# A twelve-block decoder: loads regrouped, constants prepared elsewhere, a cheaper last mixture, and the gated attention's keys made earlier

## The diff under test

- The epsilon of a layernorm is added by the aggregate: a third group of statistics, set once, carries it, and "variance plus epsilon" goes. The gated attention's two normalizations in a row become one with adjusted epsilon and gain.
- The seven small loads become one array, laid out for all partitions in DRAM, and are issued ahead of the context. The constants come in two parts; identity and window arrive as bf16 bits, with no copy on the chip. Dummy matmuls at the start go from 20 to 10.
- Output biases of six blocks leave TensorE (three-row bf16 matmuls) and are added to x by GpSimd.
- In two attentions the masked copies of the keys are made by ScalarE in four pieces, not by VectorE in one.
- The samples' mean comes as a 36th column of the one-hot matrix, not from a second reduction.
- The gated attention's keys and values of the context are made inside the block L1_ffn, through bank 3.
- The last mixture uses ScalarE's Silu, which leaves one VectorE operation a step, not two; its router works on logits with one top-8, and a tanh gives the two weights.
- `TURNS` and `HUMS` are new for all engines.

```diff
-    dve.wait_ge(*at("moments", r + 1))
-    nc.vector.tensor_scalar(z.ve, z.mv[:, 1:2], EPS, None, ALU.add).then_inc(z.sem["vareps"], 1)
+    for z in streams:   # once, at the start
+        nc.vector.memset(z.st[:, 6:8], 0.0)
+        nc.vector.memset(z.st[:, 8:9], EPS_GROUP)
...
-            sp.dma_start(consts[:, :], io["consts"]).then_inc(consts_in, 16)
-            sp.dma_start(cols[:, :], io["cols"]).then_inc(small_in, 16)
+            sp.dma_start(consts[:, 0:FIRST_CONSTS], io["consts"][:, 0:FIRST_CONSTS]).then_inc(first_in, 16)
+            sp.dma_start(consts[:, FIRST_CONSTS:NCONST], io["consts"][:, FIRST_CONSTS:NCONST]).then_inc(consts_in, 16)
+            sp.dma_start(cols[:, :], io["cols"]).then_inc(cols_in, 16)
...
+            sp.dma_start(small[:, :], io["small"]).then_inc(small_in, 16)
             sp.dma_start(ctxT_all[:, :], io["ctxT"]).then_inc(ctx_in, 16)
...
-            sp.dma_start(ln2_gain_bias[:, 0, :], io["ln2_g"].partition_broadcast(128)).then_inc(small_in, 16)
-            sp.dma_start(ln2_gain_bias[:, 1, :], io["ln2_b"].partition_broadcast(128)).then_inc(small_in, 16)
-            sp.dma_start(pad_words[:, :], io["pad"].partition_broadcast(128)).then_inc(small_in, 16)
-            sp.dma_start(amask[:, :], io["amask"]).then_inc(small_in, 16)
-            sp.dma_start(gate[:, 0:1], io["gate"].partition_broadcast(128)).then_inc(small_in, 16)
-            sp.dma_start(idx_i[:, :], io["idx"].partition_broadcast(128)).then_inc(small_in, 16)
+            sp.dma_start(wide_bias[:, :], io["wide_bias"].partition_broadcast(128)).then_inc(bias_in, 16)
...
-            bias_pe(y, c.pre + "_bo")
...
+            nc.gpsimd.tensor_tensor(z.xs, z.x, wide_bias[:, a:a + n], ALU.add).then_inc(z.sem["xs_ready"], 1)
...
+            if c.kind == "rope":
+                act.wait_ge(*at("rope", 3))
+                for j in range(HQ):
+                    nc.scalar.mul(z.kTx[:, j, :], z.kT, heads4[:, j:j + 1]).then_inc(z.sem["k_ready"], 1)
+                    yield
...
-                nc.vector.tensor_tensor(z.kTx, own4(z.kT), heads4.unsqueeze(2).broadcast_to([128, HQ, S]),
-                                        ALU.mult).then_inc(z.sem["k_ready"], 1)
...
+        def context_pe(pe, at, z, n):
+            if n:
+                pe.wait_ge(*at("c_ready", n + 1))
+            if n < 2:
+                for b in range(4 * n, 4 * n + 4):
+                    ins = nc.tensor.matmul(z.bank[3][:, (b % 4) * SC:(b % 4 + 1) * SC], w128("L2x_wkv", b), z.ctxT,
+                                           start=True, stop=True)
+            else:
+                a = 1024 + (n - 2) * 512
+                ins = nc.tensor.matmul(z.bank[3][0:SC, :], z.ctxT, w("L2x_wkv", a, a + 512), start=True, stop=True)
+            ins.then_inc(z.sem["c_psum"], 1)
+
+        def context_act(act, at, z, n):
+            act.wait_ge(*at("c_psum", n + 2))
...
+            if n < 2:
+                nc.scalar.copy(z.kT8[:, 4 * n:4 * n + 4, :].rearrange("p b k -> p (b k)"),
+                               z.bank[3][:, 0:4 * SC]).then_inc(z.sem["c_ready"], 1)
+            else:
+                a = (n - 2) * 512
+                nc.scalar.copy(z.v8[0:SC, a:a + 512], z.bank[3][0:SC, :]).then_inc(z.sem["c_ready"], 1)
...
             for blk in range(3):
                 yield from hums(z, 1, 2)
                 l1_linear_pe(pe, at, z, z.xnT, 2 * blk, 2 * blk + 1)
                 yield
-                yield from hums(z, 2, 6)
-                flip_pe(pe, at, z, z.xm, blk + 2, bank=3)
+                context_pe(pe, at, z, blk + 1)
+                yield
+                yield from hums(z, 2, 5)
+                flip_pe(pe, at, z, z.xm, blk + 2)
...
-            for n, op in ((0, ALU.max), (1, ALU.add)):
-                nc.vector.tensor_reduce(k.red[:, n, :].rearrange("p (b j) -> p b j", b=QUARTERS), scores, AX.X,
-                                        op).then_inc(z.sem["smp_red"], 1)
-                yield
+            nc.vector.tensor_reduce(top, scores[:, :, :, 0:NSAMP], AX.X, ALU.max).then_inc(z.sem["smp_red"], 1)
+            yield
...
-            normed_dve(dve, at, z, z.x, z.xn)
-            dve.wait_ge(*at("xn_ready", 1))
-            stats_dve(dve, at, z, z.xn, 1)
-            yield
-            normed_dve(dve, at, z, z.xn, z.xm, 1)
+            normed_dve(dve, at, z, z.x, z.xm)
...
-                    nc.scalar.activation(z.sg[:, j % 2, :], gate_ps, ACT.Tanh, scale=0.5).then_inc(z.sem["sg_ready"], 1)
+                    nc.scalar.activation(z.sg[:, j % 2, :], gate_ps, ACT.Silu).then_inc(z.sem["sg_ready"], 1)
...
-                    nc.vector.scalar_tensor_tensor(out=z.val[:, j % 2, :], in0=sg, scalar=1.0, in1=gate_ps, op0=ALU.add,
-                                                   op1=ALU.mult).then_inc(z.sem["hold_ready"], 1)
-                    dve.wait_ge(*at("hold_ready", j + 1))
-                    nc.vector.tensor_tensor(out, z.val[:, j % 2, :], value_ps, ALU.mult).then_inc(z.sem["f_ready"], 1)
+                    nc.vector.tensor_tensor(out, sg, value_ps, ALU.mult).then_inc(z.sem["f_ready"], 1)
...
+            nc.vector.tensor_copy(logits, z.bank[3][:, 0:E3]).then_inc(step, 1)
+            nc.vector.max(top, logits).then_inc(step, 1)
+            nc.vector.tensor_scalar(z.router_max[:, 0:1], top[:, 0:1], top[:, 1:2], -0.5, ALU.add, ALU.mult).then_inc(step, 1)
+            nc.vector.match_replace(gone, pair, logits, GONE).then_inc(step, 1)
+            nc.vector.tensor_scalar(gone, gone, GONE, 0.5, ALU.is_equal, ALU.mult).then_inc(step, 1)
+            nc.vector.scalar_tensor_tensor(out=z.gates, in0=r[:, 3, :], scalar=1.0, in1=gone, op0=ALU.add,
+                                           op1=ALU.mult).then_inc(z.sem["step_done"], 1)
...
-HUM_START = 20
+HUM_START = 10
```

More of the change, by code:

```diff
@@ L44 @@
 EPS = 1e-5
+EPS_GROUP = EPS * D
+TWICE_EPS = EPS / (1.0 + EPS)
+TWICE_GAIN = (1.0 + EPS) ** -0.5
 SCALE8 = float(DH) ** -0.5
@@ L83 @@
         ("L2x_g", 1), ("L2x_b", 1), ("L2f_b1", 4), ("L3x_bq", 1), ("L3x_bv", 1), ("L0f_b2", 128)]
[L84 to L88, removed]
+ROWS = [("L0a_b2", 128), ("L0f_rb", E0), ("L3x_bo", 128), ("L1f_bias", 768)]
+WIDE_BIAS = [("L0x_bo", 128), ("L1a_bo", 128), ("L1x_bo", 128), ("L2a_bo", 128), ("L2x_bo", 128), ("L2f_b2", 128)]
+CONSTS = [("ident", 128), ("heads4", 4), ("heads4s", 4), ("ident_bf", 64), ("window_bf", 64), ("drop", 2), ("pack", OW),
+          ("rank", 8), ("part", 1), ("bdiag", 128), ("bdiag16", 16), ("cos", 128), ("sin", 128)]
+SMALL = [("ln2", 2 * D), ("amask", SC), ("pad", NB * SCW // 4), ("gate", 1), ("idx", NSAMP)]
 def offsets(table):
@@ L100 @@
 RAT, NROWS = offsets(ROWS)
-_later = RAT["L1a_bo"][0]
+BAT, NBIAS = offsets(WIDE_BIAS)
+_later = RAT["L3x_bo"][0]
 _part = (NROWS - _later) // 4
@@ L106 @@
 KAT, NCONST = offsets(CONSTS)
+FIRST_CONSTS = KAT["drop"][0]
+SAT, NSMALL = offsets(SMALL)
 def merged(*parts):
@@ L228, in build @@
         setup_a = semaphore("setup_a")
-        setup_q = semaphore("setup_q")
+        late_set = semaphore("late_set")
         half_set = semaphore("half_set")
         mask_set = semaphore("mask_set")
+        mean_set = semaphore("mean_set")
         lora_psum = semaphore("lora_psum")
         lora_set = semaphore("lora_set")
-        low_psum = [semaphore("low_psum%d" % i) for i in range(NB)]
-        low_set = [semaphore("low_set%d" % i) for i in range(NB)]
         stored = semaphore("stored")
@@ L287, in build, with part_of_small @@
         ident, heads4, heads4s = const("ident"), const("heads4"), const("heads4s")
+        ident_bf, window_bf = const("ident_bf").bitcast(BF16), const("window_bf").bitcast(BF16)
+        def part_of_small(name):
+            at, n = SAT[name]
+            return small[:, at:at + n]
+        ln2_gain_bias = part_of_small("ln2").rearrange("p (a d) -> p a d", a=2)
+        amask, gate_in, idx_i = part_of_small("amask"), part_of_small("gate"), part_of_small("idx").bitcast(I32)
+        pad_flags = part_of_small("pad").bitcast(U8).rearrange("p (b k) -> p b k", b=NB)[:, :, 0:SC]
         def un(t, u):
@@ L447, in bias_pe, with residual_dve, biased_dve, biased_pool @@
             nc.tensor.matmul(dst, ones_bf[:, 0:n], rows_bf[:, at + a:at + a + D], start=True, stop=False)
-        def residual_dve(dve, at, z, src):
+        def residual_dve(dve, at, z, src, base=None):
             dve.wait_ge(*at("y_psum", 1))
-            nc.vector.tensor_tensor(z.x, z.x, src, ALU.add).then_inc(z.sem["x_done"], 1)
+            nc.vector.tensor_tensor(z.x, z.x if base is None else base, src, ALU.add).then_inc(z.sem["x_done"], 1)
+        def biased_dve(dve, at, z, src):
+            dve.wait_ge(*at("xs_ready", 1))
+            residual_dve(dve, at, z, src, z.xs)
+        def biased_pool(pool, at, z, name):
+            if name == "L2x_bo":
+                pool.wait_ge(late_set, 3)
+            pool.wait_ge(bias_in, 16)
+            a, n = BAT[name]
```

(115 more changed lines are left out.)

219 lines of the change are left out of this document (96 added, 123 removed), and 47 rows, old and new, of the table TURNS.

## The computation

```python
x = x + L0_attn(ln(x))        # window of 32, then ff with its own two layernorms
x = x + L0_xattn(ln(x), ctx)  # 16 heads of 8, additive mask and padding flags
x = x + L0_ffn(ln(x))         # 8 experts, top 1, hidden 512: a * sigmoid(g)
x = x + L1_attn(ln(x))        # 3d rope
x = x + L1_xattn(ln(x), ctx)
x = x + L1_ffn(ln(x))         # three blocks of two dequantized + low-rank linears
x = x + L2_attn(ln(x))        # per head the 25 queries with the largest
                              # max(sample scores) - mean(sample scores), 35 samples
x = x + L2_xattn(ln(x), ctx)  # normalizes its input AGAIN, 16 heads of 64,
                              # out = tanh(gate) * (attn @ w_out + b_out)
x = x + L2_ffn(ln(x))
x = x + L3_attn(ln(x))        # linear attention
x = x + L3_xattn(ctx, ctx, ln(x))
# L3_ffn: 8 experts, hidden 256, the two best renormalized
p = softmax(h @ wg.T); w2, i2 = top_k(p, 2); w2 = w2 / sum(w2)
y = (silu(h @ w1[e].T) * (h @ w3[e].T)) @ w2[e].T
x = x + sum_e weight_e * y_e
```

## Where the time went without the edit

| | |
|---|---|
| three timed runs | 275.54 us median (274.65 to 275.83) |
| the profiled execution: its time, its span on the slowest core | 276.21 us, 274.4 us |
| busy: TensorE, VectorE, ScalarE, GpSimd | 248.0, 180.6, 145.1, 36.0 us |
| dummy matmuls (L427) | 119, 36.1 us busy |
| power of -0.5 on GpSimd (L410) | 36, mean 552 ns |
| 12 to 30 us: TensorE, VectorE busy; granted clock | 14.76, 7.32 us; 0.91 |
| 120 to 150 us: TensorE, VectorE, ScalarE busy | 28.06, 16.77, 18.48 us |
| 150 to 175 us | 21.89, 19.27, 10.27 us |
| 175 to 200 us | 22.96, 16.29, 13.02 us |
| 230 to 260 us | 26.95, 23.86, 9.94 us |
| 260 to 274 us | 11.57, 11.42, 3.56 us |
| table loads on ScalarE | 5, each 1.3 us |

### One profiled run, no edit

The page is one execution under the profiler, slowest core; times in us unless marked ns, Lnnn a source line. Parts: engine busy times, 40 slices in busy tenths (PEclk is TensorE's granted clock), DMA queues, the critical chain, the costliest instruction groups (busy, mean ns, idle before and its releaser), DMA issues.

```text
span 274.4 us, 5432 instructions; the slowest of 8 cores (270.9 to 274.4 us)
## 1 busy us (share of the span) xinstructions
PE 248.0 (90%) x1969; PEld 182.8 (67%) x1986; DVE 180.6 (66%) x649; ACT 145.1 (53%) x417; POOL 36.0 (13%) x75
## 2 busy tenths in 40 slices
PE   8986999999999997889999987999899998988895
PEld 2455647789999966557564535567577775757794
DVE  2317697567778794794735689772766235778996
ACT  2552568568886765297553236464457444423331
POOL 2005320050000000000103110010313110110000
PEclk9997999999999999999999999999999999999999
DMA  7439999600000005500000000000000000000000
GB/s 157 81 95 339 340 294 404 258 0 2 0 5 0 2 0 222 239 1 4 0 2 0 0 0 2 1 1 2 2 0 2 0 0 4 0 1 2 0 4 19
DMA packets 4353, 17.08 MB, mean 62 GB/s; under 512 B 1123, under 2 KB 2019, under 8 KB 3558
## 3 DMA queue, kind: packets, MB, share of 16 engines
q1 hardware_dynamic: 4326, 16.72, 18.4%
HBM read 16.59 MB, written 0.13 MB: 61 GB/s over the span
## 4 chain that ended last, share of the span: by engine, by line
PE 52%; DVE 27%; ACT 7%; DMA 5%; issue 4%; SPq 2%; POOL 2%; DVEq 0%; ACTq 0%
PE ps L958 6%; PE ps L959 5%; DMA idx_i<-in_idx 5%; PE ps L931 5%; DVE smx L607 5%; PE ps L427 3%; DVE p L611 3%; PE ps L518 3%; PE ps L534 2%; PE ps L540 2%; ACT p L581 2%; PE ps L438 2%; POOL rstd L410 2%; DVE xn L414 2%; DVE val L1067 2%
## 5 line engine op out<-in xcount | busy, mean ns | idle before, releaser
L410 POOL TENSOR_TENSOR rstd<-ve,neghalf 128x1 f32<-128x1 f32 x36 | 19.9, 552 | 169.8 <-DVE ve L406 169.8
L958 PE MATMUL ps<-xnT,w_all 128*128 128x128 f32 x192 | 38.6, 283 | 1.3 <-DVE hT L1070 0.9
L959 PE MATMUL ps<-xnT,w_all 128*128 128x128 f32 x192 | 37.1, 275 | 0.0
L427 PE MATMUL ps<-zeros_bf 128*128 128x512 bf16 x119 | 36.1, 380 | 0.6 <-issue 0.3
L931 PE MATMUL ps<-w_all,hT 128*128 128x128 f32 x192 | 32.0, 280 | 1.5 <-DVE acc L1111 1.1
L958 PEld LDWEIGHTS ps<-xnT,w_all 128*128 128x128 f32 x192 | 29.3, 192 | 3.9 <-DVE hT L1070 1.7
L998 ACT ACTIVATE sg<-ps,gate_half 128x128 f32<-128x128 f32 x64 | 23.9, 373 | 11.5 <-PE ps L959 8.5
L959 PEld LDWEIGHTS ps<-xnT,w_all 128*128 128x128 f32 x192 | 29.2, 192 | 0.0
L931 PEld LDWEIGHTS ps<-w_all,hT 128*128 128x128 f32 x192 | 26.3, 192 | 2.9 <-DVE acc L1111 2.5
L518 PE MATMUL ps<-consts,p 128*128 128x128 f32 (+1 forms) x128 | 20.4, 284 | 5.6 <-ACT p L581 3.8
L1064 DVE SCALAR_TENSOR_TENSOR hT<-sg,val 128x128 f32<-128x128 f32 x64 | 17.4, 291 | 9.9 <-ACT val L999 9.7
(11 more groups left out here) (295 smaller groups left out, 465.4 us busy)
## 6 DMA issues: line engine op xcount, KB each, us to landing
w_all<-in_w SPq DMA_DIRECT2D x4, 1536.0 KB, 24.5
w_all<-in_w SPq DMA_DIRECT2D x1, 3076.0 KB, 12.3
w_all<-in_w SPq DMA_DIRECT2D x1, 2048.0 KB, 30.7
w_all<-in_w SPq DMA_DIRECT2D x5, 256.0 KB, 20.6
w_all<-in_w SPq DMA_DIRECT2D x1, 768.0 KB, 26.9
w_all<-in_w SPq DMA_DIRECT2D x1, 512.0 KB, 6.3
wt<-in_qw SPq DMA_DIRECT2D x1, 384.0 KB, 24.3
scl<-in_scl SPq DMA_DIRECT2D x1, 384.0 KB, 25.5
```

The source lines that it names most:

```text
L410: nc.gpsimd.tensor_tensor(z.rstd, z.ve, neghalf[:, :], ALU.pow).then_inc(z.sem["rstd"], 1)
L427: nc.tensor.matmul(z.bank[bank][:, a:512], zeros_bf[:, 0:128], zeros_bf[:, a:512], start=True, stop=True)
L958: nc.tensor.matmul(gate_ps, m.weights(j, "gate"), z.xnT, start=True, stop=True)
L959: nc.tensor.matmul(value_ps, m.weights(j, "value"), z.xnT, start=True, stop=True).then_inc(z.sem["f_psum"], 1)
```

## Measured

Faster: a run takes 5.1% less time than it did.

The changed kernel takes 261.13 us (259.99 to 262.11, 6 runs) beside 275.13 us (274.14 to 276.25) for the kernel before on the same chips. The ratio is 0.9488, with a 95% interval of 0.9461 to 0.9514: 14 us less; the forecast was 11.5 us less. Medians and ranges are of all executions, while ratios leave out the slow ones (over 1.5% above the fastest of the same kernel, or with one half of the cores over 1% longer at a lower clock).

The account below looks back on a forecast made before the run. No single engine bounds the kernel: two streams take turns, the chain alternating between TensorE and VectorE. Terms 3 + 2.5 + 2 + 4 + 2 = 13.5 us, less 2 us taken back, gave 264 us, range 257 to 271 us.

Parts of the forecast that it names:

- Start: Kernel start: one dense array removes nearly all of VectorE's 2.7 us wait, perhaps half of its 2.1 us constants wait; 3 us.
- Layernorms: All layernorms: 36 removed operations of 0.153 us make 5.5 us, half hidden behind the other stream; 2.5 us gained.
- Picked attention: Attention with picked queries: one of two reductions goes, 1.4 us for two streams, and the keys' mask leaves VectorE; 2 us.
- gated attention: Gated attention: key and value matmuls leave the chain and the second normalization goes; of about 8 us, 4 us counted.
- Held back: 2 us taken back for stages where ScalarE's four small key copies and GpSimd's bias adds now arrive last.
- Last mixture: Last mixture: one of two VectorE operations a step and most of the router's go; 2 us after added table loads.
- The way to a slower kernel: Later stages: fewer dummy matmuls and thinner TensorE drop the granted clock, and Silu and Exp change tables several times; 278 us.

## Review

### Why the time fell, and why the prediction was right in the sum and wrong in its terms

The forecast was 264 us, between 257 and 271, and the kernel took 261.13 us. The main cause of the 14 us is that work and waits left the chain in two places: the picked and gated attention of the third layer fell from 59.8 to 51.8 us, and the last mixture from 31.0 to 25.1 us (mean of the cores in the profiles). The other stages together gave 1.7 us; these profiles differ by 15.6 us, the timed medians by 14.0. Undoing the parts one by one, as told below, shows the cause in both places. The instruction order and the output biases moved to GpSimd were never undone alone, so their share stays open. The terms of the sum did not all hold.

**Start, forecast 3 us: missed, it gave nothing.** The step was that one dense array of constants in place of seven small loads would free VectorE of a 2.7 us wait and half of a 2.1 us one, and that GpSimd's longer wait for the same load (12.6 us) held nobody up. VectorE's waits went, but the first block ended at 28.4 us before and after, because GpSimd's wait moved. In GpSimd's new order, stream 1's wait for the array stands ahead of stream 0's first power of -0.5, which waited 7.0 us for data that it does not use; TensorE, with ten dummy matmuls less, stood 4.9 us and then ran partly at the lower of its two clock levels (0.82 granted between 12 and 30 us; both numbers from the slowest core). The two cores that kept the full clock ended the block at 26.2 and 27.1 us, so the loss is in part the wait and in part the clock that fell behind it. With nothing altered but two of GpSimd's first hand-over counts, so that both powers come ahead of the wait, all cores kept the full clock, the block ended at 24.3 us and the kernel took 256.66 us. The gain of regrouping the loads was there, 4 us, and was lost to the order of one engine's waits.

**Layernorms, forecast 2.5 us: not seen, and open.** The step was that half of 36 removed VectorE operations of 0.153 us each lay on the chain. From the first cross-attention to the second feed-forward all changes together gave 0.7 us at full clock (126.3 to 125.6 us), and the masked keys account for more than that: with them back on VectorE this stage took 127.0 us. Taken at its face, something else in it, the keys and values taken in or the new order, cost about 0.7 us or more, and the layernorm's share can't be told from it. The stage from the low-rank feed-forward to the last cross-attention, with six normalizations, grew by 0.4 us. The operation was not put back alone.

**Picked attention 2 us and gated attention 4 us: right in kind, 8 us instead of 6.** Each of three parts is needed. With masked keys and samples' mean back on VectorE the time rose by 3.8 us, of which 2.9 us show at full clock, about half of them in these two attentions; with the second normalization back it rose by 6.0 us; with keys and values made in the gated attention again, and dummy matmuls in the places in the second feed-forward that they leave, by 9.8 us. They add to more than the 8 us. A likely reason, not shown, is that the instruction order was made for their absence, so that an undone part costs more than the part brought. The step that was mis-sized is the 4 us for the gated attention. Its sum had no term for TensorE's clock, which was named only as a way to a slower kernel: the matmuls that were moved, and the waits that were removed, also keep that clock up. Without keys and values and without dummies in those places of the second feed-forward the granted clock was 0.50 from 140 to 160 us and the kernel took 282.37 us, slower than before the change. With the second normalization back TensorE was busy for 0.54 us between 181 and 183 us, the granted clock then was 0.50, and four query matmuls (eight in the trace, which records an fp32 matmul as two) that took 1.16 us in the changed kernel took 2.08 us. The Trainium skill (TensorE: Matmul & The Clock Gate, section "HAM oscillation — how this bites in real kernels") tells of a kernel whose TensorE waits long enough after each short burst to be throttled again, so that the next burst starts cold. The trace agrees for those query matmuls.

**Held back, 2 us for ScalarE's key copies and GpSimd's bias adds arriving last: not seen.** With the masked keys and the samples' mean back on VectorE the kernel was slower, so the copies on ScalarE did not cost what they saved. The bias adds were not undone.

**Last mixture, forecast 2 us: 5.9 us, mis-sized by a factor of three.** The step that failed was that TensorE was nearly as full as VectorE, so that little would be left to win. TensorE was shown 90% busy, but the trace has a matmul record only every 0.145 us (an fp32 matmul is two records); with VectorE out of the way there is one every 0.116 us. With the step's one VectorE operation after Silu turned back into two the mixture took 27.7 us, and with the old router too 33.2 us (32.2 us on the one core at full clock). The short router is thus the larger part, which the prediction named without a price of its own. One more table load came, 1283 ns, not two. The Trainium skill (ScalarE: Activation LUTs, section "What ACT_TABLE_LOAD costs") measures about 1283 ns for a load of any set, and the trace agrees.

**The way to a slower kernel, 278 us by a falling clock:** it did not come, but it is near. With keys and values back in the gated attention and nothing in their place the kernel took 282.37 us, about half of the rise by that road. The changed kernel kept 114 of 119 dummy matmuls.

The sum was near by luck, as errors of opposite sign met: 3 us too much at the start and up to 2.5 us for the layernorms, against 4 us too little in the mixture, 2 us in the attentions and 2 us held back.

### What to carry to other kernels

When TensorE shows 90% busy in a stage, divide the time by the matmul records and compare with a stage that is known to be dense: 0.145 us against 0.116 us, over some 205 records, was the whole 5.9 us that the busy share denied. When loads are regrouped, read the waits of every engine again: a wait moved ahead of an unrelated small operation took back about 4.8 us here. Price work that fills a hole in TensorE's stream also by the clock that it holds up; here that was some 9.5 us, as much as its place.

### What the runs showed that was not expected

- Stages repeat within 0.1 us from core to core at full clock (59.8 us for the picked and gated attention on all eight cores before; 51.3 or 51.4 us on seven after), and cores differ by dips of the clock: one dip cost 3.3 us in the attentions (54.7 against 51.4 us) and 2.5 us ahead of them in the kernel before (128.8 against 126.3). In four of the changed kernel's six executions the slowest core, and so the metric, is the one with the lowest mean clock.
- A single GpSimd power, 0.55 us long, placed behind the wrong wait cost the whole kernel about 4.8 us (by the interval 2.9 to 6.8 us).
- Ten moved matmuls for each stream, 3.5 us in a row before the change (1.74 and 1.73 us), hold the clock: without them it was 0.50 to 0.73 from 130 to 180 us on the slowest core. Four dummy matmuls at each of their places do it as well.
- TensorE's busy share does not show the clock: at a granted clock of 0.50 it was shown 8.87 and 9.65 us busy in 10 us.
